# Two layer norms of the second batch moved into the first batch's middle stage, a split of h2 taken apart, one bank wait changed

**Profile.** One profiled execution on the slowest core, in us unless ns is written; L12 is line 12 of the kernel. 1 busy time (PEld: TensorE's weight loads), 2 busy tenths in 40 slices (PEclk: granted clock), 3 DMA queues, 4 the chain that ended last, 5 costly groups with the idle time before them and its releaser, 6 DMA issues.

```text
span 354.7 us, 5538 instructions
## 1 busy us (share of the span) xinstructions
PE 334.5 (94%) x2110; PEld 289.6 (82%) x2110; DVE 248.1 (70%) x410; ACT 161.0 (45%) x280; POOL 175.0 (49%) x180
## 2 busy tenths in 40 slices
PE   8899996999989888989999999999999999999996
PEld 4659795777877776678989899999999999999996
DVE  4576799759576677967899973747978796474442
ACT  1559654573668984145288422233432222222220
POOL 2447888279779575297999500004990740000000
PEclk9699999999999999999999999999999999999999
DMA  8990100000000007000000026100101001010011
GB/s 263 384 342 5 58 2 0 0 2 1 2 1 2 0 2 252 0 3 0 2 0 3 0 91 222 61 0 0 63 0 61 0 3 59 2 59 2 0 59 61
DMA packets 14620, 18.31 MB, mean 52 GB/s; under 512 B 1538, under 2 KB 12674, under 8 KB 14594
## 3 DMA queue, kind: packets, MB, share of 16 engines
q1 hardware_dynamic: 13794, 16.90, 14.2%
q10 hardware_dynamic: 800, 1.05, 0.9%
HBM read 13.76 MB, written 4.19 MB: 51 GB/s over the span
## 4 chain that ended last, share of the span: by engine, by line
PE 57%; DVE 14%; ACT 10%; POOL 7%; issue 7%; DMA 2%; SPq 1%; DVEq 0%; ACTq 0%; POOLq 0%
PE psT L1016 21%; PE psQ L1016 13%; PE psK L1016 11%; PE psQ L1184 3%; DMA rawcat<-wmod 2%; PE psG L1138 2%; PE psG L1184 2%; ACT hhi L540 2%; DVE a L868 2%; ACT hfull L540 2%; DVE stats L724 2%; PE psK L1092 1%; POOL hlo L385 1%; ACT uk L570 1%; POOL qs L400 1%
## 5 line engine op out<-in xcount | busy, mean ns | idle before, releaser
L619 ACT ACTIVATE act<-psT,b1c 128x512 f32<-128x512 f32 x64 | 43.9, 687 | 112.1 <-PE psT L1016 81.5
L868 DVE CAST a_late<-act 128x512 fp32r<-128x512 f32 x32 | 17.1, 535 | 31.9 <-ACT act L619 31.9
L412 POOL TENSOR_TENSOR w1split<-rawcat,w1split 128x256 fp32r<-128x256 f32 x16 | 15.0, 943 | 46.7 <-ACT w1split L603 46.7
L1016 PE MATMUL psT<-h2hi_even,w1split 128*128 128x512 f32 x128 | 35.7, 401 | 1.5 <-DVE h2lo_even L856 1.5
L1016 PE MATMUL psT<-h2hi_odd,w1split 128*128 128x512 f32 x128 | 35.2, 397 | 0.0
L868 DVE CAST a<-act 128x512 fp32r<-128x512 f32 x32 | 22.6, 705 | 18.0 <-ACT act L619 17.9
L1138 PE MATMUL psG<-xhat,kf 128*128 128x257 f32 x128 | 29.6, 383 | 4.4 <-DVE kf L778 3.4
L870 DVE TENSOR_TENSOR a<-act,a 128x512 fp32r<-128x512 f32 x32 | 32.5, 1016 | 1.1
L1138 PEld LDWEIGHTS psG<-xhat,kf 128*128 128x128 f32 x128 | 23.8, 189 | 9.8 <-DVE kf L778 5.2
L870 DVE TENSOR_TENSOR a_late<-act,a_late 128x512 fp32r<-128x512 f32 x32 | 28.6, 895 | 1.1
L1016 PEld LDWEIGHTS psT<-h2hi_even,w1split 128*128 128x128 f32 x128 | 22.1, 190 | 4.8 <-DVE h2lo_even L856 1.9
(11 more groups left out here) (163 smaller groups left out, 851.9 us busy)
## 6 DMA issues: line engine op xcount, KB each, us to landing
rawcat<-w SPq DMA_DIRECT2D x4, 1024.0 KB, 6.1
xres<-x SPq DMA_DIRECT2D x7, 512.0 KB, 9.4
out<-xres SPq DMA_DIRECT2D x7, 512.0 KB, 2.9
rq<-ropeq SPq DMA_DIRECT2D x4, 512.0 KB, 10.3
rawcat<-wmod SPq DMA_DIRECT2D x1, 1024.0 KB, 8.5
xres<-x ACTq DMA_DIRECT2D x1, 512.0 KB, 3.7
rawcat<-wmod SPq DMA_DIRECT2D x1, 512.0 KB, 5.7
tq<-wqk ACTq DMA_DIRECT2D x1, 512.0 KB, 6.9
```

The source lines that it names most:

```text
L412: pool.tensor_tensor(w1split[:, f, 1, :, :], w1raw[:, :, at], w1split[:, f, 0, :, :].bitcast(F32), ALU.subtract).then_inc(s_w1, 1)
L619: act_e.activation(act[t % 2][:], psT[:, t % 2, :], ACT.Relu, bias=b1c[:, b, f:f + 1]).then_inc(s_act, 1)
L868: dve.tensor_copy(ahi[t % RING], act[t % 2][:]).then_inc(s_ahi, 1)
L1016: mm = pe.matmul(ps, lhs[k][a], rhs[k][r], start=first and j == 0, stop=last and j == len(passes) - 1, skip_group_check=shared)
```

**Starting point.**

| what | before |
|---|---|
| median of 3 runs | 355.87 us |
| the profiled execution, its own time | 356.51 us |
| its span in the profile | 354.7 us |
| PE busy | 334.5 us (94%) |
| DVE busy | 248.1 us (70%) |
| ACT busy | 161.0 us (45%) |
| POOL busy | 175.0 us (49%) |
| granted TensorE clock | 0.99 of full speed |

**Task.**

```python
# x: (2, 2048, 256); 16 heads of 16; 8 experts of 256 x 1024
sa, ca, ga, sb, cb, gb = rows of silu(c) @ wmod          # one of each per batch
ga, gb = sign(g) * maximum(abs(g), 0.25)
h = layernorm(x) * (1 + ca) + sa
q, k, v = split(h @ W_qkv); q, k = rope(q), rope(k)
qf, kf = elu(q / 4) + 1, elu(k) + 1
kv, ksum = kf^T v, sum_t kf                              # over all 2048 tokens
out = (qf kv) / maximum(qf . ksum, 1e-6)
x = x + ga * (out @ W_out)
h = layernorm(x) * (1 + cb) + sb
e = argmax(mean_t(h) @ Wr + br)                          # one expert per batch
x = x + gb * (relu(h @ W1[e] + b1[e]) @ W2[e] + b2[e])
```

**Patch.** Four edits. The norm of chunk 2 of batch 1 moves, on all three engines, from the end of the first batch's middle stage to its beginning: its statistics stand behind the last `q_feature` of the loop, its root ahead of the last `q_rope`, its scaling behind the copy of the turned sums. The norm of chunk 3 of batch 1 moves from the second batch's chunks 0 and 1 to the second half of the first batch's middle stage. In the second batch's last chunk the two instructions of `h2_split(0)` stand on either side of the last `k_feature`, and `q_feature(b, 2)` moves behind `den_scale(b, 0)`. The first key product of batch 1 waits for the last spread denominators' copy to be done (`s_rw`) instead of for the last scaled q (`s_qs`).

```diff
@@ GpSimd
                         if b >= 1 and c == 1:
-                            norm(0, b, 3)
                             norm(1, b - 1, 3)
...
                     if b + 1 < B and c == NC - 1:
                         norm(0, b + 1, 1)
+                    if b + 1 < B and c == NC - 1:
+                        norm(0, b + 1, 2)
                     q_rope(b, c)
...
                 q_scale(b, 2)
+                if b + 1 < B:
+                    norm(0, b + 1, 3)
                 norm(1, b, 0)
                 q_scale(b, 3)
...
                     norm(1, b, 1)
-                    norm(0, b + 1, 2)
@@ ScalarE
-                    if c == 0:
+                    if (b, c) == (0, 0):
                         normalise_first(b, 2)
...
-                    if c == 1:
+                    if (b, c) == (0, 1):
                         normalise_first(b, 3)
...
                 act_e.activation(uk_flat[:, 0:512], psK[:, 1, :], ACT.Copy).then_inc(s_HTe, 1)
+                if b + 1 < B:
+                    normalise_first(b + 1, 2)
...
                 rden_wide(b, 3)
+                if b + 1 < B:
+                    normalise_first(b + 1, 3)
                 normalise(b, 0)
@@ VectorE
+            def h2_low(c):
+                dve.wait_ge(s_h2h, c + 1)
+                dve.tensor_tensor(h2lo[c % 2][:], h2T[:, c // NC, :, toks(c % NC)], h2hi[c % 2][:].bitcast(F32),
+                                  ALU.subtract).then_inc(s_h2, 1)
...
                 if c == 0:
                     dve.wait_ge(s_q, B * NC)
+                    dve.tensor_copy(h2hi[0][:], src).then_inc(s_h2h, 1)
+                    return
...
                 dve.tensor_copy(h2hi[c % 2][:], src).then_inc(s_h2h, 1)
-                dve.wait_ge(s_h2h, c + 1)
-                dve.tensor_tensor(h2lo[c % 2][:], src, h2hi[c % 2][:].bitcast(F32), ALU.subtract).then_inc(s_h2, 1)
+                h2_low(c)
...
+                    if (b, c) == (B - 1, NC - 1):
+                        h2_split(0)
                     if c == NC - 1:
                         k_feature(b, c)
-                    if c >= 1:
+                    if (b, c) == (B - 1, NC - 1):
+                        h2_low(0)
+                    elif c >= 1:
                         q_feature(b, c - 1)
-                    if (b, c) == (B - 1, NC - 1):
-                        h2_split(0)
-                    elif c < NC - 1:
+                    if b + 1 < B and c == NC - 1:
+                        norm_stats(0, b + 1, 2)
+                    if c < NC - 1:
                         q_products(b, c)
...
                     if b >= 1 and c == 0:
-                        norm_stats(0, b, NC - 1)
                         norm_stats(1, b - 1, NC - 1)
...
                 den_scale(b, 0)
+                if b == B - 1:
+                    q_feature(b, NC - 2)
                 q_products(b, NC - 1)
...
                 q_feature(b, NC - 1)
+                if b + 1 < B:
+                    norm_stats(0, b + 1, NC - 1)
...
                     norm_stats(1, b, 1)
-                    norm_stats(0, b + 1, 2)
                     residual(b, 2)
@@ TensorE, k_product
                 elif b >= 1:
-                    pe.wait_ge(s_qs, b * NC)
+                    pe.wait_ge(s_rw, b * (NC - 1))
                     pe.wait_ge(s_dch, b * NC)
```

**Forecast.** TensorE was taken to set the end, with ScalarE feeding it in the second batch's chunks and VectorE the next limit. Gains of 2.8 + 0.7 + 0.9 + 0.4 - 0.1 = 4.7 us gave 351.2 us, between 349.8 and 353.2.

**Effect.** Faster: a run takes 0.99% less time than it did.

The changed kernel takes 352.30 us (median of 4 runs, 351.99 to 353.47) beside 355.93 us before (355.86 to 356.37). The ratio is 0.9901, with a 95% interval of 0.9887 to 0.9915: by the ratio 3.5 us faster (3.0 to 4.0), less than the 4.7 us of the sum, and inside the stated range.

A forecast was written before the change was run, and what follows sets the result against it.

The forecast's parts named there:

- TensorE sets the end, and what it gains arrives whole.: After 165 us of the span TensorE runs almost without a gap, so earlier gains should reach the end whole.
- The three waits behind the moved scalings of chunks 2 and 3: Second batch's chunks: TensorE's waits for two scalings (1.0, 0.9 us) and the modulated chunk (0.9 us) should go, 2.8 us.
- The exact bank wait: TensorE's wait for the last scaled q, 0.9 us, should go.
- a way to a slower time: Chunk 3's root on GpSimd delays ScalarE's first modulation some 1.7 us, moved scalings find no idle time: 356.8 us; slower, 0.03.
- The later norm on ScalarE's queue: Second batch's chunks: of TensorE's 1.1 us wait for this norm 0.7 us gained, its scaling still standing behind a modulation.
- The split of h2: TensorE's 1.5 us wait for h2's low half should go, but most comes back through VectorE; 0.4 us kept.
- The statistics added to the first batch's middle stage: On VectorE they fall into its waits; the first costs at most 0.1 us.

The follow-up runs named there:

- the moved gating: The changed kernel with the gating of batch 1's output weights moved on VectorE from the second chunk to the last one: 352.0 us, ratio 0.9878.

**Why the prediction had the direction and the place right and the size too large.**

The lengths here are times in the traces from the first product of the first batch's combined weights to the last product of the kernel: 279.99 us before, 277.01 after, a gain of 2.98. They are good to about 0.1 us. A "turn" is a transposition on TensorE, and the "sum" of a chunk adds its keys and values up.

The main cause of the measured 3.5 us is that the scalings of two norms, 2.06 us each, left the queue of ScalarE in the second batch's chunks, where TensorE waited on that queue, for a place where ScalarE was idle; and that TensorE's first key product of that batch no longer waits for GpSimd's last scaled q. With the norms put back and the rest kept the kernel gained 0.33% on before instead of 0.99%; with the old bank wait put back it gained 0.33% as well. Point by point:

- "TensorE sets the end, and what it gains arrives whole." Right: what was gained by the first output product of batch 1 (2.98 us) is what was gained at the last product.
- The three waits behind the moved scalings of chunks 2 and 3, forecast to go, 2.8 us. Right in size: the stretches with them became 1.07, 0.58 and 1.07 us shorter, 2.72 in all. The waits for the two scalings went; the one for the modulated chunk fell only from 0.9 to 0.3 us.
- The exact bank wait (the second batch's first key product waits for the copy of the denominators and no longer for the last scaled q), forecast 0.9 us. Right for the change made: 1.0 us. But it was counted as a term by itself, and it is not one. The moved root of chunk 3 (1.8 us on GpSimd, 82.34 to 84.15 of the span) stands ahead of the last scaled q, so with the old wait put back in the changed kernel TensorE waits 2.1 us there instead of 0.9, and the length grows by 2.37 us. The prediction named that root only as a way to a slower time, through ScalarE's first modulation; the new wait is what keeps it off TensorE's path. The way it feared cost nothing: the first modulation in the second batch's chunks starts 0.94 us later (22.14 instead of 21.20 us of the length), but its low part on GpSimd does not (24.97 instead of 25.15).
- The later norm on ScalarE's queue (the second norm of the first batch's chunk 3, for whose turn TensorE waits), forecast 0.7 us gained. This is the step that failed: 0.8 us were lost there, a miss of 1.5 us, nearly all of the gap between the forecast 4.7 us and the trace's 3.0. The scaling did move up on ScalarE, but ScalarE then waited 1.27 us for the rope of q from GpSimd. That rope was late since VectorE's feature of q was issued 0.03 us after a GpSimd rope instruction and stood until it was done, 2.34 us instead of 1.23; before the change VectorE had been first by 0.07 us and GpSimd had waited. With GpSimd made to wait for that feature, TensorE's wait fell from 1.4 to 0.5 us, the step brought 0.60 us, close to the forecast 0.7, and the length fell to 275.63 us, a gain of 4.4 us on before; with VectorE made to wait for GpSimd it was 277.19 us, a gain of 2.8 us. So the path through the norm was read rightly, and what the forecast left out is the clash of VectorE and GpSimd ahead of it. Which of the two comes first was in part luck: a kernel with the same instructions up to there (the split of h2 taken back) had VectorE first by 0.08 us and a length of 275.44 us.
- The split of h2 (its high part cast on VectorE ahead of the last feature of k, and q's feature moved behind the first denominator), forecast 0.4 us kept of 1.5. The mechanism was right and the rest too large: nothing was kept. The first hidden product starts 1.85 us sooner relative to the sum before it. But 0.38 us were lost ahead of that sum, where the moved cast held up GpSimd's rope of k (1.18 us instead of 0.73) and TensorE's wait for the feature of k rose from 0.7 to 1.2 us; the prediction had put that at nothing. Another 1.43 us went behind it, since VectorE waits 1.64 us for the key sums and then works off q's feature in the chain. With the split put back, it is 224.92 us from the last turn ahead of it to the end, with it 224.89.
- The statistics added to the first batch's middle stage, forecast at most 0.1 us. Right: the products of that stage lie within 0.02 us of before.

The traces explain 3.0 us, the lower end of the interval of the 3.5 us measured. Where the other 0.5 us come from stays open. Single executions spread by more (the kernel before took 353.8 to 356.9 us over two chips), and an execution in which VectorE comes first gains more (4.4 and 4.5 us of length in the two traces that have the moved norms and that order). How often the order falls either way in the timed runs was not counted, as only one execution of each kernel is traced: with the moved norms and no added wait GpSimd was first in three traces (the changed kernel, the old bank wait, the moved gating) and VectorE in one (the split taken back); in the two traces with the norms where they stood before, VectorE was first by 0.06 and 0.07 us.

**What to carry to other kernels.**

When work is taken off a feeding engine's queue, look next at the pairs of VectorE and GpSimd instructions that will start together: the engine that comes second waits for the whole of the other, and 0.1 us in who comes first was worth 1.5 us at the end here. If one order is the better one, fix it by a semaphore wait. Here it cost at most 0.2 us of length (275.63 beside 275.44 where VectorE came first by itself) and made the kernel 1.4 us faster than the other order fixed in the same way; the gain in time on the changed kernel itself is not clear of the noise (ratio 0.9871, 0.9854 to 0.9888, beside 0.9901, 0.9887 to 0.9915). And an exact wait should be valued together with the work that is put ahead of the event it used to wait for: here the wait that it removed was 0.9 us before, and 2.4 us of length were lost when it was taken back beside the moved norms.

**What the runs showed of the hardware.**

A VectorE instruction that reads two inputs from SBUF and a GpSimd instruction of the same kind did not run side by side in the pairs above. The one issued second took its own time plus what the first had left, less 0.1 to 0.15 us: q's feature 2.34 us instead of 1.23 behind a GpSimd instruction, a GpSimd rope instruction 2.31 us instead of 1.28 behind q's feature, and before the change a GpSimd instruction on 4 elements per partition took 1.17 us instead of 0.20 while VectorE worked on the feature of k:

```profile
106.63 1.17 POOL L372 TENSOR_TENSOR nmr<-consts,mrs 128x4 f32<-128x4 f32 x1
```

A VectorE instruction with one input in PSUM is not held up: the products of k's rope at 105.33 and those of the low half on GpSimd at 105.72 in the changed kernel overlap and take 1.22 and 2.37 us, as ever. A VectorE cast of 128x1024 from SBUF to SBUF, which has one input, did hold GpSimd up: a rope instruction issued 0.32 us into it took 1.18 us instead of 0.73, and 0.73 again with the cast put back behind the features. The Trainium skill, "SBUF — State Buffer", section "Who interferes with whom", says that a VectorE instruction with two SBUF inputs contends with a GpSimd instruction that reads SBUF. In section "SBUF: two separate sides" it says that whichever starts first gets the shared port pair for the whole instruction and the other is blocked. The traces agree, to 0.15 us, with the numbers above. What had not been expected is how far so small a difference in issue carries.
